# Where three pieces of the statistics and the scale are made: ratios taken earlier, a root as exp(ln/2), bias rows on POOL

### Which function is being tuned?

```python
xn = _layernorm(x, axis=-1)              # (x - mean) / sqrt(var + 1e-5), x: 32 x 1024 x 512

def attn(u, W_x, W_dt, b_dt, log_A, D_param):
    delta_r, Bm, Cm = jnp.split(u @ W_x.T, [64, 80], axis=-1)
    delta = jax.nn.softplus(delta_r @ W_dt.T + b_dt)
    A_bar = jnp.exp(delta[..., None] * -jnp.exp(log_A))
    b_el = delta[..., None] * Bm[:, :, None, :] * u[..., None]
    # h[l] = A_bar[l] * h[l-1] + b_el[l], 16 states for each of 512 channels
    y = jnp.einsum('bldn,bln->bld', h, Cm)
    return y + u * D_param

def fake_quant_fp8(t):                   # one scale for the whole tensor
    amax = jnp.max(jnp.abs(t))
    scale = 448.0 / jnp.maximum(amax, 1e-12)
    return (t * scale).astype(jnp.float8_e4m3fn).astype(jnp.float32) / scale

def ffn(x, weight, bias):
    return jnp.einsum('bsd,od->bso', fake_quant_fp8(x), fake_quant_fp8(weight)) + bias

out = x + attn(xn, ...) + ffn(xn, weight, bias)
```

### What does the change do?

The long call of `ratios` covers groups 8 to 43 and stands behind group 46; it covered groups 8 to 59 and stood behind group 62. The last call covers 20 groups instead of 4. The root of the maximum is ScalarE's Ln followed by Exp with scale 0.5, both in the table set that is loaded, in place of Sqrt between two table loads; the floor of 1e-30 goes under the maximum, set ahead of the loop. The five instructions on VectorE that make the bias rows at slot 5 of the first chunk become six on GpSimd, behind `rstd_scaled` and ahead of its first product.

```diff
-PART_A, PART_B = 8, 60
+PART_A, PART_B = 8, 44
 ...
 DVE_EARLY = {... 40: ["turn0", "turn1"], 42: ["turn2", "turn3"],
-             62: ["part_B"]}
+             46: ["part_B"]}
 ...
+            pool.wait_ge(vectors_loaded, 16 * 3)
+            pool.wait_ge(rstd_scaled, 1)
+            g.tensor_scalar(bias2, bias2, scales[0:2, 4:5], 1.0, ALU.mult, ALU.mult).then_inc(bias_part, 1)
+            pool.wait_ge(bias_part, 1)
+            g.tensor_copy(bias_hi.bitcast(F32R), bias2).then_inc(bias_part, 1)
+            pool.wait_ge(bias_part, 2)
+            g.tensor_tensor(bias2, bias2, bias_hi, ALU.subtract).then_inc(bias_part, 1)
+            pool.wait_ge(bias_part, 3)
+            g.tensor_scalar(bias2, bias2, ident[0:2, 1:2], 1.0, ALU.mult, ALU.mult)
+            g.tensor_scalar(bias_hi, bias_hi, ident[0:2, 0:1], 1.0, ALU.mult, ALU.mult).then_inc(bias_part, 1)
+            pool.wait_ge(bias_part, 4)
+            g.tensor_tensor(bias_r, bias_hi, bias2, ALU.add).then_inc(bias_ready, 1)
 ...
             for unit in range(DECAYS_BEFORE):
                 decay(0, 0, *divmod(unit, NC))
-            a.preload_act_table(ACT.Sqrt)
             act.wait_ge(ratio_ready, 1)
-            a.activation(root[:, 0:1], highest[:, 5:6], ACT.Sqrt).then_inc(root_ready, 1)
-            a.preload_act_table_set("natural_log_exp_and_others")
+            a.activation(root[:, 2:3], highest[:, 5:6], ACT.Ln).then_inc(logarithm_ready, 1)
+            act.wait_ge(logarithm_ready, 1)
+            a.activation(root[:, 0:1], root[:, 2:3], ACT.Exp, scale=0.5).then_inc(root_ready, 1)
 ...
-            def bias_rows():
-
-                link(v.tensor_scalar(bias2, bias2, scales[0:2, 4:5], None, ALU.mult))
-                link(v.tensor_copy(bias_hi.bitcast(F32R), bias2))
-                link(v.tensor_tensor(bias2, bias2, bias_hi, ALU.subtract))
-                link(v.tensor_scalar(bias2, bias2, ident[0:2, 1:2], None, ALU.mult))
-                v.scalar_tensor_tensor(bias_r, bias_hi, ident[0:2, 0:1], bias2, ALU.mult, ALU.add).then_inc(bias_ready, 1)
 ...
             dve.wait_ge(zeroed, 1)
+            link(v.memset(highest[:, 3:4], 1e-30))
 ...
             ratios(PART_B, groups, 2)
-            link(v.tensor_reduce(highest[:, 5:6], highest[:, 0:3], AX_X, ALU.max))
+            link(v.tensor_reduce(highest[:, 5:6], highest[:, 0:4], AX_X, ALU.max))
             dve.sem_inc(ratio_ready, 1)
             dve.wait_ge(root_ready, 1)
-            link(v.tensor_scalar(root[:, 0:1], root[:, 0:1], 1e-30, None, ALU.max))
 ...
-                        if kind == "first" and slot == 5:
-                            bias_rows()
```

More of the change, by code:

```diff
@@ L295, in build @@
         root_ready = sem("root_ready")
+        logarithm_ready = sem("logarithm_ready")
+        bias_part = sem("bias_part")
         BT_scaled = sem("BT_scaled")
```

### What did one profiled run look like?

How to read it: one execution, slowest core, us unless ns; L and a number is a source line. 1 busy time by engine, 2 the same in 40 slices (tenths; PEclk the granted TensorE clock), 3 DMA queues, 4 the chain that set the end, 5 groups by cost and what they waited for, 6 DMA issues and landing times.

```text
span 967.5 us, 17372 instructions; the slowest of 8 cores (957.8 to 967.5 us)
## 1 busy us (share of the span) xinstructions
PE 838.6 (87%) x6110; PEld 711.0 (73%) x6110; DVE 879.3 (91%) x866; ACT 892.4 (92%) x1678; POOL 821.5 (85%) x626
## 2 busy tenths in 40 slices
PE   4879898893499889997998899899879998997997
PEld 4868777792478766886887688678757876886786
DVE  3688989998899899999999999999999999998997
ACT  4597999978879998999999999999999999999992
POOL 4445685662499999999999999999999999999997
PEclk9597899956699999999999999999999999999999
DMA  9999999981013113211411231123124113111211
GB/s 283 323 338 311 299 307 332 339 313 33 12 36 97 41 49 98 89 48 52 142 41 40 105 94 44 56 88 89 45 55 137 51 44 95 50 42 46 99 57 64
DMA packets 40731, 118.13 MB, mean 122 GB/s; under 512 B 5091, under 2 KB 5091, under 8 KB 33478
## 3 DMA queue, kind: packets, MB, share of 16 engines
q1 hardware_dynamic: 40646, 117.04, 37.7%
HBM read 108.37 MB, written 8.65 MB: 121 GB/s over the span
## 4 chain that ended last, share of the span: by engine, by line
ACT 50%; PE 7%; DVE 3%; issue 2%; POOL 0%; POOLq 0%; DVEq 0%; ACTq 0%
ACT avals L571 24%; ACT bT L565 22%; PE BP L1107 3%; DVE h L904 2%; PE Y L1065 2%; ACT xn L526 2%; PE M L979 1%; ACT delta L551 1%; ACT L553 1%; ACT xnT L538 1%; PE Y L1084 0%; POOL h L497 0%; ACT L549 0%; PE Y L1074 0%; PE Y L1087 0%
## 5 line engine op out<-in xcount | busy, mean ns | idle before, releaser
L497 POOL TENSOR_TENSOR h<-h,crep 128x1024 f32<-128x1024 f32 x256 | 602.9, 2371 | 16.0 <-DVE h L904 5.5
L1107 PE MATMUL BP<-ident,bT 128*128 128x128 f32 x2048 | 324.8, 282 | 58.1 <-DVE h L904 43.3
L565 ACT ACTIVATE bT<-duT,BT 128x512 f32<-128x512 f32 x512 | 359.5, 711 | 7.7 <-PE BP L1107 7.0
L571 ACT ACTIVATE avals<-delta,Aneg 128x512 f32<-128x512 f32 x512 | 357.3, 711 | 0.1
L1107 PEld LDWEIGHTS BP<-ident,bT 128*128 128x128 f32 x2048 | 232.5, 142 | 152.6 <-DVE h L904 80.2
L904 DVE TENSOR_TENSOR_SCAN h<-avals,state,BP 128x512 f32<-128x512 f32 x256 | 309.6, 1263 | 15.4 <-PE BP L1107 12.6
L1065 PE MATMUL Y<-ident,h 128*128 128x128 f32 x2048 | 308.0, 274 | 12.3 <-POOL h L497 12.2
L904 DVE TENSOR_TENSOR_SCAN h<-avals,BP 128x512 f32<-128x512 f32 x256 | 297.0, 1206 | 22.5 <-PE BP L1107 18.4
L1065 PEld LDWEIGHTS Y<-ident,h 128*128 128x128 f32 x2048 | 240.1, 141 | 15.0 <-POOL h L497 14.9
L1044 PEld LDWEIGHTS BP<-xt 128*128 128x128 f32 x384 | 60.9, 235 | 31.1 <-ACT xt L582 30.4
L450 POOL TENSOR_TENSOR bT<-bT 128x1 f32<-128x1 f32 x64 | 12.1, 189 | 83.7 <-DVE bT L845 83.7
(11 more groups left out here) (163 smaller groups left out, 990.3 us busy)
## 6 DMA issues: line engine op xcount, KB each, us to landing
crep<-c_rows SPq DMA_DIRECT2D x128, 256.0 KB, 3.2
h<-in_L_attn_u SPq DMA_DIRECT2D x24, 1024.0 KB, 12.9
avals<-in_L_attn_u SPq DMA_DIRECT2D x23, 1024.0 KB, 12.2
xt<-in_L_attn_u SPq DMA_DIRECT2D x8, 1024.0 KB, 7.2
duT<-in_L_attn_u SPq DMA_DIRECT2D x8, 1024.0 KB, 12.5
bT<-in_L_attn_u SPq DMA_DIRECT2D x7, 1024.0 KB, 11.7
out<-xt SPq DMA_DIRECT2D x7, 1024.0 KB, 5.9
delta<-in_L_ffn_weight SPq DMA_DIRECT2D x1, 1024.0 KB, 19.1
```

What stands on the lines that cost most here:

```text
L497: g.tensor_tensor(hn, hn, crep[:, step % NCREP].unsqueeze(1).to_broadcast([P, NC // 2, L]), ALU.mult).then_inc(prod_done, 1)
L565: ins = a.activation(bT[:, s % NB, i], duT[:, q, i], ACT.Copy, scale=BT[:, q, i, n:n + 1])
L571: a.activation(avals[:, (K * NS + n) % NA, c], delta[:, q, c], ACT.Exp, scale=Aneg[:, c, n:n + 1]).then_inc(a_ready, 1)
L1107: last = t.transpose(BP[unit % NBP][:, j * P:(j + 1) * P], bT[:, buffer, j, c * P:(c + 1) * P], ident[:, :])
```

### How long did it take before?

| what | value |
|---|---|
| time, median of 3 runs | 972.76 us (970.99 to 975.28) |
| the profiled execution's own time | 969.55 us |
| its span, on its slowest core | 967.5 us (cores: 957.8 to 967.5) |
| busy share: PE, DVE, ACT, POOL | 87%, 91%, 92%, 85% |
| 165 to 180 us, busy of 15.00 us: DVE, ACT, POOL | 15.00, 14.81, 9.98 |
| 193 to 218 us, busy of 25.00 us: PE, DVE, ACT, at granted clock 0.50 | 25.00, 22.88, 19.20 |
| 290 to 330 us, busy of 40.00 us: DVE, ACT, POOL | 37.82, 39.97, 38.97 |
| 500 to 700 us, busy of 200.00 us: DVE, ACT, POOL | 189.81, 199.66, 193.76 |
| DVE, the five instructions of the bias rows (2 x 512) | from 255.43 to 262.24 us |
| DVE, `rstd_scaled` follows the instruction at L884 | starts 241.05, 0.24 us |
| DVE, WxT and xnT times a scale (L886, L887) | 241.44 to 243.05 us |
| ACT, the root (L647), then a table load (L648) | 236.49, 0.20 us; 236.71, 1.28 us |
| POOL on 512 elements of a partition, statistics stage | TENSOR_SCALAR 0.69 us, TENSOR_TENSOR 1.04 us |

### What was predicted before the run?

At the end of the statistics everything waits for the amax, and from 290 us ScalarE sets the pace. Earlier scales 2.0, bias rows 4.3, less 0.3 for ratios behind group 46, give 6.0 us, to 966.8 us, range 963 to 971.

### What happened to the run time?

The kernel needs nearly the same time, 0.39% less.

The changed kernel takes 968.29 us (median of 11 runs, 964.5 to 972.5), the kernel before 972.43 us in the same session, 4.1 us more by the medians. The ratio over all these runs is 0.9961 with a 95% interval of 0.9943 to 0.9979; that is 3.8 us, with an interval of 2.0 to 5.5 us, and the text goes by it. The profiled execution took 964.50 us with a span of 962.4 us. In a second session the kernel before stood at 972.18 us (29 runs). Medians take in all runs; the ratios leave out the few in which the cores of one die were slowed down together.

A forecast was written before the change was run, and what follows sets the result against it.

The forecast's parts named there:

- a hold of 6.8 us: Bias rows on VectorE between scans: ScalarE stood 4.84 us and GpSimd 4.13 us, so moving them wins 4.1 to 4.8 us.
- The bias rows on GpSimd fit into its wait: About 4.9 us of work in GpSimd's 19.18 us wait, of which 8 us are left behind the scales.
- VectorE would catch up by 2.8 us: End of the statistics: without the long ratios, VectorE's last reduction ends at 231.8 us, not 234.63; 2.8 us won.
- the scales come 2.0 us earlier: End of the statistics: the sum for ratios and root, after the longer last call and Ln with Exp, is 2.0 us.
- My charge of 0.3 us: Late statistics: 2.6 us of ratios behind group 46, where VectorE is fully busy but catches up before 218 us; costs 0.3 us.
- that term I had at 0.7: Last call of the ratios, before the maximum: growing from 16 columns to 80 costs 0.7 us more.
- Ln and Exp instead of Sqrt: Root of the maximum: 0.3 us over one Sqrt, a VectorE instruction of 0.2 us goes; table loads lay beside waits.
- the term of the bias rows: First chunk: moving the bias rows from VectorE to GpSimd wins 4.1 to 4.8 us, entered in the sum as 4.3.
- over 0.5%: Whole kernel: faster by more than 0.5%, chance 0.64; within 0.5% had 0.31, slower 0.05.
- The strongest way to be slower: Ratios behind group 46 push ScalarE, through four buffers of squares, and TensorE into longer low clock; 974.5 us; slower 0.05.
- The terms named for it: Late statistics, slower case: the whole 2.6 us of ratios and some 5 us more of low clock outweigh the gains.

### Why was the prediction right on the direction and the range, and one step wrong?

The main cause of the outcome: the five small VectorE instructions that made the bias rows stood between two scans of the first chunk for 6.8 us (255.43 to 262.24). With them on GpSimd, a core takes 719.15 us from its first scan to its end instead of 723.65, 4.5 us less. With that part of the change alone it is 719.56 us, and the kernel is 0.9969 of before (0.9954 to 0.9984). The rest of the change, the ratios and the root, is worth nothing on cores whose TensorE keeps its clock; on a core at the lower clock the ratios can be worth some 2 us, by an estimate that compares two cores of different profiles (2.8 less 0.7).

**Why a hold of 6.8 us was worth 4.5 (predicted 4.1 to 4.8): right.** The hold of VectorE had been predicted to cost what GpSimd and ScalarE stood still. GpSimd had just begun one product and had a state copy and another product queued when the scans stopped, and ran dry only for 4.13 us (4.13 or 4.14 on all eight cores); ScalarE worked ahead into its rings and stood 4.84 us (4.4 to 5.8). Behind the hold GpSimd works without a gap, so its lost time is what counts. Another 0.4 us are GpSimd's copy and product beside VectorE's small instructions (0.38 and 2.53 us, after the change 0.20 and 2.37). Counted from the first scan, the start of its products shows where the time went and that it never came back (starts in the timelines of core 3; the two kernels agree to 0.2 us up to the third product):

| product | before | after | difference |
|---|---|---|---|
| third | 13.6 us | 13.4 us | 0.2 |
| fourth | 20.5 us | 15.9 us | 4.6 |
| fifth | 25.1 us | 20.6 us | 4.5 |
| 32nd, the last of the first chunk | 107.4 us | 102.8 us | 4.6 |
| end of the span | 723.2 us | 718.0 us | 5.2 |

From 290 us on ScalarE hardly waits (after the change 40.00 us busy of 40.00 to 330 us, and 198.70 of 200.00 from 500 to 700), and the gain was still there at the end: 4.5 us as the mean over 8 cores.

TensorE's clock is a rival here that the prediction didn't have. In the hold TensorE had little to do (0.4 to 0.9 us busy in the 7.5 us from 11.5 us behind the first scan), and in the next 7 us its granted clock was 0.50 to 0.62 on every core of before, against 1.00 on six cores after. That is not what cost the 4.5 us: cores 2 and 3 after the change had 0.64 in the first of these stretches and 0.78 or 0.79 in the second, and took 717.9 and 718.0 us from the first scan to the end, less than any other.

**The bias rows on GpSimd fit into its wait: right, with luck.** I summed 4.9 us of work by the durations of the statistics stage, in the 8 us that are left behind the scales; it took 7.7 us, as two of the six ran beside VectorE instructions (2.00 and 1.58 us against 0.68 alone) and the two with two inputs 1.26 and 1.28 us instead of 1.04. They ended 0.17 us before the scan that GpSimd waits for, so the size was off by 2.8 us and little more would have cost time. With the rows left out on both engines it was 719.59 us from the first scan to the end, as with them.

**With the long ratios moved ahead, VectorE would catch up by 2.8 us at the end of the statistics, and the scales come 2.0 us earlier: wrong, and this is the step that failed.** I read it from the slowest core, where TensorE had had the lower of its two clocks (granted 0.50) from 193 to 218 us and VectorE showed waits. On six of the eight cores it had none: it worked back to back, and its last reduction ended 5.9 us behind ScalarE's last moment on core 2. On an engine that sets the pace, a call moved ahead by 16 groups is only paid earlier. With the ratios moved alone, the stretch from group 42 (the last point ahead of both places of the long call) to the reduction for the maximum stayed at 68.03 us (68.04 before), and the kernel at 1.0015 of before (0.9995 to 1.0035). With the long call left out, 2.86 us went from the same stretch on two cores, and 2.77 on a third. My charge of 0.3 us for the call behind group 46 is the same mistake from the other side: it cost its full 2.86 us there. On a core at the lower clock the step holds: with the ratios moved alone, one core (clock 0.65, then 0.50) had its last reduction 2.3 us behind ScalarE's last moment instead of 5.1. That the kernel as a whole gets faster by it isn't shown. What was gained by 64 columns less in the long call, 0.67 us, was lost by 64 more in the last one (2.28 us against 1.61); that term I had at 0.7.

**Ln and Exp instead of Sqrt, about 0.1 us more in all: right.** From the maximum to the first scan it takes 8.13 us instead of 8.08; the table loads of before lay beside waits. They show only once VectorE has caught up, on a core at the lower clock: with the ratios moved and Sqrt kept, one core needed 9.04 us, as a load of 1.28 us ran until 235.49 while the maximum was ready at about 234.5. No run has the new root alone.

**The sum.** Predicted were 2.0 + 4.3 - 0.3 = 6.0 us, to 966.8 us; the stages give 0 + 4.5 = 4.5 us, and the runs 3.8 us (2.0 to 5.5), to 968.29 us. The measured time lies in the range of 963 to 971, although a third of the forecast gain never came: that is owed to the width of the range, and the term of the bias rows alone gives 968.5. I had called over 0.5% likeliest; with 0.39% it came out just below. The strongest way to be slower, a longer stretch at the low clock through the buffers of squares, has no sign in the traces: in the 25 us from 193 us the slowest core after the change had the full clock, and cores 2 and 3, at 0.81, showed no wait of VectorE either. (The terms named for it, 2.6 and some 5 us against 6.3, give 974.1 us and not 974.5.) Whether the change makes such stretches rarer or more frequent isn't shown; they also stand in the profiles of other kernels with the ratios moved or left out.

What stays open: the slowest core decides the time, and which one that is depends on when it is through with group 42 (see below) and on its waits behind it. In the profile of before it was the core with 69.71 us. Means over cores show the 4.5 us well, but the time of the slowest core scatters by some us from run to run, and how often a core at the lower clock is the slowest one wasn't counted.

### What carries over to other kernels?

Read the stage on a second core before you move work within it. An idle bracket on the slowest core can come from that core's lower clock, and on an engine that is back to back elsewhere, moving work gains nothing on the cores without it; only work taken away or given to another engine does. Small instructions between the links of a serial chain cost the time they stand there, waits for another engine's instructions included: put them on an engine that is waiting at that moment. And count what the next engine still has queued: it is the part of a hold that costs nothing.

### What did the runs show of the hardware?

**VectorE and GpSimd held each other up.** Timeline of before, core 3, VectorE's instructions of the bias rows:

```profile
255.43 2.32 DVE L773 TENSOR_SCALAR xt<-xt,scales 2x512 f32<-2x512 f32 x1
257.79 0.42 DVE L774 CAST xt<-xt 2x512 fp32r<-2x512 f32 x1
258.24 2.72 DVE L775 TENSOR_TENSOR xt<-xt 2x512 f32<-2x512 f32 x1
261.00 0.47 DVE L776 TENSOR_SCALAR xt<-xt,ident 2x512 f32<-2x512 f32 x1
```

The same form took 2.32 us once and 0.47 us the other time. GpSimd ran a product with two inputs from 255.34 to 257.47 and another from 257.88 to 260.41; both long VectorE records end 0.3 to 0.6 us behind those. All eight cores show the same durations within 0.02 us. By an estimate from the rows (0.47 us for the first alone, and 0.64 for the third, as VectorE took 1.28 for two products of 512 elements at 155.59 us on core 2), 3.9 of the 6.8 us were waiting for GpSimd and not work. After the change the roles turned: GpSimd's TENSOR_SCALAR of 2 x 512 took 2.00 us and 1.58 us while VectorE scaled xnT (1.28 us) and masked xq (1.20 us), and 0.68 us alone; VectorE's two took no longer than before. The Trainium skill, "SBUF — State Buffer", section "SBUF: two separate sides", calls the port pair of the two engines "an **exclusive lock**, not a bandwidth split": a GpSimd instruction that reads SBUF and a VectorE instruction that is in a two-port mode or has two inputs in SBUF don't share it, and whichever starts first has it to its end. These rows agree: each long instruction ends 0.3 to 0.6 us behind the other engine's.

**Eight cores with the same program are up to 11 us apart at group 42.** VectorE's products behind that group ended between 157.0 and 168.0 us in the profile of the kernel with the long ratios left out, between 163.5 and 172.5 in that with the ratios moved alone, and between 157.6 and 166.8 in that of before. Two cores of before in the window from 50 to 100 us, first core 6, then core 7:

```profile
50.00:100.00 50.00, 43.34 (x275) 40.87 (x275) 42.04 (x54) 43.37 (x117) 24.06 (x39) 0.74 0.98 319
```

```profile
50.00:100.00 50.00, 37.85 (x313) 34.08 (x313) 48.55 (x60) 48.75 (x134) 27.24 (x43) 1.00 1.00 350
```

Core 7 had the full granted clock and moved 350 GB/s; core 6 was at 0.74 on average and moved 319 GB/s. Core 7 reached its first scan at 233.7 us, core 6 at 242.4. That scatter is larger than the gain of this change. It is why the changed kernel's first scan starts later in the two profiled executions (at 242.2 us as a mean of the cores, against 240.4) although the stretch that the change touches is no longer: group 42 was done at 166.0 us as a mean, against 163.7. One profile of each kernel can't tell whether the change has a part in that. Which of clock and DMA came first isn't shown.
